# Attention values with V as the stationary operand, padded to the full array, and probabilities scaled before they are transposed

### What does this kernel compute?

```python
sim = jnp.einsum('bhid,bjd->bhij', q, k) * SCALE
sim = sim + attn_bias              # then the causal mask and the padding mask
attn = jax.nn.softmax(sim, axis=-1)
out = jnp.einsum('bhij,bjd->bhid', attn, v)
out = out.transpose(0, 2, 1, 3).reshape(b, n, HEADS * DIM_HEAD)
return ln(out @ Wout, g_out)
```

### What does the change do?

V is stored twice, each copy 128 columns wide with zeros in the half of the other head of a pair. It becomes the stationary operand, and the transposed probabilities of 128 or 256 queries move. The two heads of a pair accumulate into one group in `bank_pv`, which comes out transposed already; ScalarE copies it to `oT`. The transposition of the outputs and its turns in `bank_m` go. VectorE scales each head's probabilities by the inverse sums ahead of the transposition. `probT` has four buffers instead of two.

```diff
-            def values(h, b):
...
-                pt, o = probT[:, h % 2, :], (h % 4) * DH
-                out0 = bank_pv[:, o:o + DH]
-                out1 = bank_pv[:, 4 * DH + o:4 * DH + o + DH]
-                nc.tensor.matmul(out0, pt[:, 0:P], val[:, 0, :], start=True, stop=True)
-                nc.tensor.matmul(out1, pt[:, P:2 * P], val[:, 0, :], start=True, stop=False)
-                nc.tensor.matmul(out1, pt[:, 2 * P:3 * P], val[:, 1, :], start=False, stop=True).then_inc(pv_done, 1)
-
-            def o_transposes(g, bo, b, has):
...
+            def values(g, b):
+                n = b * PAIRS + g
+                pe.wait_ge(pt_copied, 2 * n + 2)
...
+                wait(pe, o_copied, n)
+                first, second = (probT[:, (2 * g + j) % 4, :] for j in range(2))
+                pv = bank_pv[:, 0:S]
+                nc.tensor.matmul(pv, val[:, 0, 0, :], first[:, 0:S], start=True, stop=False)
+                nc.tensor.matmul(pv, val[:, 0, 1, :], second[:, 0:S], start=False, stop=False)
+                nc.tensor.matmul(pv[:, P:S], val[:, 1, 0, :], first[:, S:S + P], start=False, stop=False)
+                nc.tensor.matmul(pv[:, P:S], val[:, 1, 1, :], second[:, S:S + P], start=False,
+                                 stop=True).then_inc(pv_done, 1)
...
             def copy_o(g, b, has):
-                copy_m(f"OT{g}", b, has,
-                       oT[:, 2 * g:2 * g + 2, :].rearrange("p j (t s) -> p (j t) s", t=T)).then_inc(m_free, 1)
+                act.wait_ge(pv_done, b * PAIRS + g + 1)
...
+                nc.scalar.activation(oT[:, g, :].rearrange("p (t s) -> p t s", t=T),
+                                     each_reversed(bank_pv[:, 0:S]),
+                                     ACT.Copy).then_inc(o_copied, 1)
...
-            def normalise_values(g, b):
-                dve.wait_ge(pv_done, b * HEADS + 4 * g + 4)
-                V.reciprocal(r_sum[:], s_sum[:, :, 4 * g:4 * g + 4]).then_inc(sum_ready, 1)
...
+            def invert_sums(h, b):
+                dve.wait_ge(e_ready, b * HEADS + h + 1)
+                V.reciprocal(r_sum[:, h % 4, :], s_sum[:, :, h]).then_inc(sum_ready, 1)
+
+            def normalise(h, b):
+                dve.wait_ge(sum_ready, b * HEADS + h + 1)
+                for t, (at, w) in enumerate(((SB0, P), (SB1, S))):
+                    i = V.tensor_scalar(prob[:, h % 4, at:at + w], prob[:, h % 4, at:at + w],
+                                        r_sum[:, h % 4, t:t + 1], None, ALU.mult)
+                i.then_inc(p_ready, 1)
...
                     ahead = h + LEAD
+                    if att and ahead - 1 < HEADS:
+                        invert_sums(ahead - 1, b)
...
                     if att and ahead < HEADS:
                         score_min(ahead, b)
...
+                    if att and ahead - 1 < HEADS:
+                        normalise(ahead - 1, b)
```

More of the change, by code:

```diff
@@ L55 @@
 REL = S + P
-M_ALL = [("QP2", "att"), ("QP3", "att"), ("XT", "pre"), ("Q0", "pre"), ("OT3", "moe"), ("Q1", "pre"), ("WO", "moe"),
-         ("Q2", "pre"), ("QP4", "att"), ("QP5", "att"), ("Q3", "pre"), ("KV", "pre"), ("OT0", "att"), ("QP6", "att"),
-         ("QP7", "att"), ("OT1", "att"), ("QP0", "pre"), ("KT", "pre"), ("QP1", "pre"), ("OT2", "att")]
+M_ALL = [("QP2", "att"), ("QP3", "att"), ("XT", "pre"), ("Q0", "pre"), ("WO", "moe"), ("Q1", "pre"), ("Q2", "pre"),
+         ("QP4", "att"), ("QP5", "att"), ("Q3", "pre"), ("KV", "pre"), ("QP6", "att"), ("QP7", "att"), ("QP0", "pre"),
+         ("KT", "pre"), ("QP1", "pre")]
 Q_AT = {1: 0, 2: 1, 3: 2, 5: 3}
@@ L121, in each_reversed @@
 def each_reversed(ap):
-    return bass.AP(ap.tensor, ap.offset + P - 1, [list(ap.ap[0]), [P, 4], [-1, P]])
+    return bass.AP(ap.tensor, ap.offset + P - 1, [list(ap.ap[0]), [P, ap.free_size() // P], [-1, P]])
 def wait(eng, sem, value):
@@ L191, in build @@
         kn = sb("kn", [P, T, P])
-        val = sb("val", [P, T, DH])
+        val = sb("val", [P, T, 2, P])
         kT_hi, kT_lo = sb("kT_hi", [P, SW], F32R), sb("kT_lo", [P, SW], F32R)
@@ L197, in build @@
         s_min, s_sum = sb("s_min", [P, 4, T]), sb("s_sum", [P, T, HEADS])
-        probT = sb("probT", [P, 2, 3 * P])
-        r_sum = sb("r_sum", [P, T, 4])
-        on = sb("on", [P, 2, T, 4 * DH])
+        probT = sb("probT", [P, 4, 3 * P])
+        r_sum = sb("r_sum", [P, 4, T])
         oT = sb("oT", [P, PAIRS, S])
@@ L223, in build @@
         stage_head = later[:, 0:HEAD]
-        cond_rep = on[0:DH].rearrange("p a t d -> p (a t d)").rearrange("p (b n) -> p b n", b=B)
+        cond_rep = probT[0:DH].rearrange("p a s -> p (a s)")[:, 4 * P:4 * P + B * P].rearrange("p (b n) -> p b n", b=B)
         stage = [hid[:, 0:PIECE], hid[:, PIECE:2 * PIECE]]
@@ L291, in build @@
         batch_bias, mask_ready, half_bias = sem("batch_bias"), sem("mask_ready"), sem("half_bias")
-        s_full, s_read, p_ready = sem("s_full"), sem("s_read"), sem("p_ready")
-        pt_full, pt_copied, pv_done, on_ready = sem("pt_full"), sem("pt_copied"), sem("pv_done"), sem("on_ready")
+        s_full, s_read, e_ready, p_ready = sem("s_full"), sem("s_read"), sem("e_ready"), sem("p_ready")
+        pt_full, pt_copied, pv_done, o_copied = sem("pt_full"), sem("pt_copied"), sem("pv_done"), sem("o_copied")
         yn_ready = sem("yn_ready")
@@ L396, in p_transposes @@
                 nc.tensor.transpose(bank_pt[:, 2 * P:3 * P], p[:, SB1 + P:SB1 + 2 * P], ident).then_inc(pt_full, 1)
-            def values(h, b):
-                n = b * HEADS + h
-                pe.wait_ge(pt_copied, n + 1)
-                if h == 0:
+            def values(g, b):
+                n = b * PAIRS + g
+                pe.wait_ge(pt_copied, 2 * n + 2)
+                if g == 0:
                     pe.wait_ge(val_ready, b + 1)
-                if h % 4 == 0:
-                    wait(pe, on_ready, b * GROUPS + h // 4)
-                pt, o = probT[:, h % 2, :], (h % 4) * DH
-                out0 = bank_pv[:, o:o + DH]
-                out1 = bank_pv[:, 4 * DH + o:4 * DH + o + DH]
-                nc.tensor.matmul(out0, pt[:, 0:P], val[:, 0, :], start=True, stop=True)
-                nc.tensor.matmul(out1, pt[:, P:2 * P], val[:, 0, :], start=True, stop=False)
-                nc.tensor.matmul(out1, pt[:, 2 * P:3 * P], val[:, 1, :], start=False, stop=True).then_inc(pv_done, 1)
-            def o_transposes(g, bo, b, has):
[L414 to L420, removed]
+                wait(pe, o_copied, n)
[6 more added lines that the diff above has]
+                                 stop=True).then_inc(pv_done, 1)
             def out_projection(b, has):
                 take_m("WO", b, has)
+                pe.wait_ge(o_copied, b * PAIRS)
                 for t in range(T):
@@ L541, in turn @@
                     if moe and h == 2:
-                        o_transposes(3, m, b, has)
-                    if moe and h == 3:
                         out_projection(b, has)
@@ L563, in turn @@
                     if moe and h == 0:
-                        values(HEADS - 1, m)
+                        values(PAIRS - 1, m)
                     if moe and 6 < h < 6 + X0:
@@ L581, in turn @@
                         expert_down(h - 7, m)
-                    if att and h == 1:
-                        values(h - 1, b)
                     if pre and h in Q_AT:
@@ L588, in turn @@
                     if att and h == 6:
-                        values(h - 1, b)
+                        values(h // 2 - 1, b)
                     if moe and h == 6:
@@ L593, in turn @@
                         gate_up(0, m)
[L594 to L597, removed]
+                    if att and h >= 2 and h % 2 == 0 and h != 6:
+                        values(h // 2 - 1, b)
             def hidden_transposes(layer):
@@ L672, in copy_m @@
                 wait(act, m_full, u + 1)
-                src = each_reversed(bank_m[:]) if name[0:2] in ("QP", "OT") else bank_m[:, 0:dst.free_size()]
+                src = each_reversed(bank_m[:]) if name[0:2] == "QP" else bank_m[:, 0:dst.free_size()]
                 if scale is None:
@@ L692, in copy_o @@
             def copy_o(g, b, has):
-                copy_m(f"OT{g}", b, has,
-                       oT[:, 2 * g:2 * g + 2, :].rearrange("p j (t s) -> p (j t) s", t=T)).then_inc(m_free, 1)
+                act.wait_ge(pv_done, b * PAIRS + g + 1)
+                if g == 0 and has["moe"]:
+                    act.wait_ge(m_full, m_use("WO", b, has) + 1)
+                nc.scalar.activation(oT[:, g, :].rearrange("p (t s) -> p t s", t=T),
+                                     each_reversed(bank_pv[:, 0:S]),
+                                     ACT.Copy).then_inc(o_copied, 1)
             def copy_x(b, has):
@@ L724, in exps @@
                                              bias=s_min[:, h % 4, t:t + 1], accum_out=s_sum[:, t, h:h + 1])
-                i.then_inc(p_ready, 1)
+                i.then_inc(e_ready, 1)
             def copy_pt(h, b):
@@ L729, in copy_pt @@
```

(36 more changed lines are left out.)

### What does the profiler show before the change?

The page is one execution under the profiler, slowest core; times in us unless marked ns, Lnnn a source line. Parts: engine busy times, 40 slices in busy tenths (PEclk is TensorE's granted clock), DMA queues, the critical chain, the costliest instruction groups (busy, mean ns, idle before and its releaser), DMA issues.

```text
span 657.3 us, 13520 instructions
## 1 busy us (share of the span) xinstructions
PE 579.8 (88%) x4580; PEld 551.6 (84%) x4580; DVE 432.1 (66%) x1713; ACT 349.0 (53%) x991; POOL 335.0 (51%) x412
## 2 busy tenths in 40 slices
PE   1628939899999999999999999999999999997974
PEld 1327828799999999999999899999999999996964
DVE  5475433277766786778667876777777776764852
ACT  2114847666755666556756675566556655521210
POOL 2479899748454674558364926493639500000011
PEclk9999987999999999999999999999999999996977
DMA  6070020100000000000000000000000000000000
GB/s 181 13 277 1 21 71 27 34 1 1 2 1 2 2 10 1 1 2 1 9 2 1 1 11 1 1 1 10 1 1 2 9 2 1 1 9 0 1 9 8
DMA packets 9075, 12.04 MB, mean 18 GB/s; under 512 B 664, under 2 KB 7080, under 8 KB 8880
## 3 DMA queue, kind: packets, MB, share of 16 engines
q1 hardware_dynamic: 9008, 11.19, 5.4%
HBM read 10.11 MB, written 1.07 MB: 17 GB/s over the span
## 4 chain that ended last, share of the span: by engine, by line
PE 50%; DVE 17%; POOL 17%; issue 8%; ACT 7%; DMA 1%; DVEq 0%; POOLq 0%; ACTq 0%; SPq 0%
POOL rn L847 7%; PE bank_m L426 4%; PE bank_d L500 4%; DVE hid L1162 4%; PE bank_d L525 3%; PE bank_pv L411 2%; PE bank_pv L410 2%; PE bank_s L385 2%; POOL bias_b L265 2%; PE bank_pv L409 2%; PE bank_g L357 2%; PE bank_s L386 2%; PE bank_m L372 2%; PE bank_g L359 2%; PE bank_g L358 2%
## 5 line engine op out<-in xcount | busy, mean ns | idle before, releaser
L723 ACT ACTIVATE prob<-prob,s_min 128x129 f32<-128x129 f32 (+1 forms) x256 | 114.1, 448 | 64.6 <-DVE s_min L995 64.6
L265 POOL TENSOR_TENSOR bias_b<-bias_all,mask_row 128x257 f32<-128x257 f32 x120 | 85.1, 709 | 64.4 <-DVE mask_row L1040 64.4
L995 DVE CUSTOM_DVE_ANT_0 prob<-bank_s,bias_b 128x129 f32<-128x129 f32 (+1 forms) x256 | 81.0, 354 | 13.0 <-issue 12.8
L385 PE MATMUL bank_s<-kT_hi,qT 128*128 128x130 f32 (+1 forms) x256 | 76.6, 324 | 6.2 <-DVE s_min L995 3.6
L847 POOL TENSOR_TENSOR rn<-ss,minus_half 128x35 f32<-128x35 f32 x8 | 47.8, 5981 | 59.6 <-DVE ss L1067 59.6
L500 PE MATMUL bank_d<-down,hid 128*128 128x128 f32 x576 | 76.8, 276 | 1.2 <-DVE acc L1185 1.0
L732 ACT ACTIVATE probT<-bank_pt 128x384 f32<-128x384 f32 x128 | 62.1, 485 | 26.1 <-PE bank_pt L396 26.1
L386 PE MATMUL bank_s<-kT_lo,qT 128*128 128x130 f32 (+1 forms) x256 | 72.9, 285 | 0.0
L500 PEld LDWEIGHTS bank_d<-down,hid 128*128 128x128 f32 x576 | 70.0, 192 | 2.5 <-DVE acc L1185 2.5
L1162 DVE SCALAR_TENSOR_TENSOR hid<-act_g,bank_g 128x512 f32<-128x512 f32 x72 | 49.1, 682 | 27.8 <-ACT act_g L742 27.1
L1171 DVE TENSOR_TENSOR hid<-hid,bank_u 128x512 f32<-128x512 f32 x96 | 63.8, 665 | 3.3
(11 more groups left out here) (185 smaller groups left out, 1685.4 us busy)
## 6 DMA issues: line engine op xcount, KB each, us to landing
hid<-in_split SPq DMA_DIRECT2D x9, 295.0 KB, 2.8
bias_all<-bias_by_distance SPq DMA_DIRECT2D x4, 512.0 KB, 5.9
down<-in_down SPq DMA_DIRECT2D x1, 1984.0 KB, 12.1
out<-norm SPq DMA_DIRECT2D x8, 128.0 KB, 1.8
x_sb<-in_x SPq DMA_DIRECT2D x1, 896.0 KB, 9.4
bias_b<-in_split SPq DMA_DIRECT2D x1, 584.0 KB, 5.0
oT<-in_rows SPq DMA_DIRECT2D x1, 384.0 KB, 5.4
oT<-in_rows SPq DMA_DIRECT2D x1, 320.0 KB, 4.2
```

The source lines that it names most:

```text
L265: engine.tensor_tensor(bias_b[:, h, SB1:SB1 + S + 1], bias_all[:, h, :], mask_row[:, SB1:SB1 + S + 1], ALU.add)
L385: nc.tensor.matmul(dst, q[:, t * P:(t + 1) * P], kT_hi[:, at:at + w], start=True, stop=False)
L723: i = nc.scalar.activation(p[:, at:at + w], p[:, at:at + w], ACT.Exp, scale=-1.0, bias=s_min[:, h % 4, t:t + 1], accum_out=s_sum[:, t, h:h ...
L995: i = V.tensor_tensor_reduce(out=prob[:, h % 4, at:at + w], in0=bank_s[h % 2][:, at:at + w], in1=bias_b[:, h, at:at + w], scale=1.0, scala ...
```

### What were the times without the change?

| | before |
|---|---|
| median of 3 executions | 659.98 us (656.56 to 660.57) |
| the profiled execution, its time / its span | 659.42 / 657.3 us |
| TensorE matmul busy | 579.8 us, 88% |
| TensorE weight load busy | 551.6 us, 84% |
| VectorE busy | 432.1 us, 66% |
| ScalarE busy | 349.0 us, 53% |
| GpSimd busy | 335.0 us, 51% |
| mean granted TensorE clock | 0.966 of full speed |
| chain that ended last | PE 50%, DVE 17%, POOL 17%, issue 8%, ACT 7%, DMA 1% |

### What did the forecast say?

The prediction took TensorE as the bound, busy 62.43 of 64 us. It added 24 us of TensorE waits for hidden layers, less 6 saved, so 18 more and 678 us, range 654 to 704.

### Faster or slower?

The kernel now needs 9.1% more time.

The change made the kernel slower: 719.21 us (median, 716.1 to 720.18) against 659.24 us, a ratio of 1.0907 (95% interval 1.0858 to 1.0957). The profiled execution took 719.7 us, of which 717.9 are its span.

A forecast was written before the change was run, and what follows sets the result against it.

The forecast's parts named there:

- VectorE's scalings cost more than TensorE saves: Across eight batches, TensorE waiting on VectorE was to cost 24 us against 6 saved; slower by over 1% had chance 0.68.
- A small gain elsewhere: On TensorE, new value matmuls, dropped output transpositions and less waiting were together to save 6 us.
- the sum: The forecast's arithmetic for the whole kernel: 24 us of added TensorE waiting, less 6 saved, so 18 more and 678 us.
- 2 from the new matmuls against the lost transpositions: On TensorE, new value matmuls add 9.6 us over 64 pairs, dropped output transpositions free 11.5 us: net 2 us saved.
- shorter waits: Waits for the normalised outputs and the way to the output projection were to shrink, saving perhaps 4 us.
- The estimate of 1.33 us for a pair's values: TensorE's new group of 256, 256, 128 and 128 columns takes 1.33 us, 0.15 more, if 256 columns cost twice 128.
- The shorter way to the output projection: Between attention's values and output projection, a shorter path was to save part of perhaps 4 us.
- TensorE waits for hidden layers some 3 us more in each of eight batches: VectorE, wanting 56 to 63 of 64 us in order, delivers experts' hidden layers late: 24 us in all.
- VectorE's added work: Probability scalings and small reciprocals add 13 to 19 us per batch on VectorE, less 2.8 us of eliminations shed.
- The slow duration of 0.75 us: A 128-column VectorE operation takes 0.34 us at best, 0.75 in the median, the slow value while GpSimd worked on SBUF.

### Why was the prediction right in its direction and wrong in its size?

The forecast was 678 us, with a range of 654 to 704; measured were 719.2.

**That VectorE's scalings cost more than TensorE saves: right.** With the projection's old order, scaling the probabilities on VectorE costs 37.8 us (657.4 to 695.2 us).

**A small gain elsewhere: right in kind, too large in the sum.** The sum took off 6 us: 2 from the new matmuls against the lost transpositions, and perhaps 4 from shorter waits. With the scalings left out and the order put back, the kernel took 657.4 us, 2.4 us below the kernel before. The shorter waits did not come: that for the normalised outputs, 2.8 us in the whole run before, is gone, but the waits for hidden layers went from 5.8 to 8.9 us. The estimate of 1.33 us for a pair's values, from twice the cost of 128 columns, met mostly 1.22 to 1.34 us in the trace.

**"The shorter way to the output projection" as a saving: wrong, and this is the step that took the time out of the range.** The sum had it among the 4 us of shorter waits saved; it cost some 25. The diff moves the output projection one step earlier on TensorE and leaves the instruction that empties its PSUM bank one step later on VectorE. TensorE's next use of that bank, in the same step, then waits for VectorE to finish the step, and that waits for matmuls of the same step. Before, VectorE waited 2.6 us for the projection in a full turn (one batch's pass through the 16 steps), and TensorE did not wait for VectorE to take its result. After, TensorE stood still for 3.5 us in each of five full turns and then ran in part at the lower clock of 1.2 GHz (granted clock 0.57 of full speed over 4 us), some 5 us together. With the order alone put back the kernel took 695.2 us instead of 719.2: 24.0 us of the 60.0 us lost. With the scalings left out the same order costs 25.9 us, so the added scalings are not what makes this wait. Who frees the bank, and in which step, stands in the diff. Without the move, at 695.2 us, the time lies within the range forecast.

**"TensorE waits for hidden layers some 3 us more in each of eight batches": the right engine, mostly the wrong buffer, and too small.** VectorE's added work was sized well: 88 us over eight batches are 11.0 a batch, where 13 to 19 less 2.8 had been worked out. But the scalings cost 37.8 us, not 24. In the traces with and without them, both with the old order, TensorE's waits for hidden layers are 14.4 against 8.9 us in the whole run, 5.5 us more. Its waits for the sum of the experts' outputs are 19.3 against 1.0 us, 18.3 more, and this wait was no term of the sum. A full turn mostly takes 74.4 us with scalings and the old order, and 68.3 without them: 6 us, not 3.

Of the 41 us by which the forecast fell short, some 24 are thus the projection's move, 14 the scalings (37.8 against 24) and 4 the savings (2.4 against 6).

**The slow duration of 0.75 us taken as one of two prices: half right.** The prediction saw that a scaling is slow while GpSimd works in SBUF. It did not see that this is a wait for GpSimd's instructions to end, at any width measured: two scalings of 2 columns took 2.21 us beside two GpSimd instructions of 1.29 and 1.05 us, and all 62 pairs of over 0.6 us, of 128, ended 0.02 to 0.16 us after a GpSimd instruction did. One single scaling took 4.32 us, through six GpSimd instructions in a row. Scalings cut to 2 columns still cost 25.6 us of the 37.8; in a form that also puts out a sum, which was never slowed, they cost 10.0. The Trainium skill, "SBUF — State Buffer", section "Who interferes with whom", states that a VectorE instruction in a two-port mode and GpSimd exclude each other for whole instructions, and that tensor_scalar can take such a mode but "not the form that also writes out its accumulator". The traces agree: 214 to 4320 ns in the plain form, 201 to 216 in the other.

The main cause of the measured outcome is thus two costs that add up: some 37 us from scaling the probabilities in VectorE's order, of which at least 12 are waits for GpSimd, and some 25 us from the output projection's move ahead of the instruction that empties its bank. The rest of the change saves 2 us.

Open is how the scalings' other 26 us, or fewer, divide between columns and instructions in the plain form. In the form that also puts out a sum, scalings of 2 columns with the readings of their sums cost 10.0 us and full width another 15.8. Moving VectorE's emptying of the bank one step earlier as well was not tried.

### What carries over to other kernels?

When a diff moves work to an earlier step on one engine, follow its buffer to the instruction that frees it, and see in which step of which in-order engine that stands; a wait there can need work that comes after the move. Before adding work on SBUF alone to VectorE, look at what GpSimd does in the same steps: the price of a narrow instruction can be the rest of a long GpSimd one, or of several in a row. Busy time that fits in an engine's gaps (77% here) does not mean that it costs nothing, since in-order work delays what stands behind it.

### What did the runs show of the hardware?

After a wait of 3.5 us in an otherwise full stream of matmuls the granted clock was 0.57 of full speed over the next 4 us, where it had been 1.00; by the rows at either level this cost another 1.6 us per turn. The form of tensor_scalar that puts out a sum takes 0.33 to 0.48 us for 128 and 256 columns, and 0.08 us to read the sum out, whether GpSimd works or not. A plain scaling of two columns takes 0.21 us at best and took 4.32 us once, while GpSimd ran six instructions in a row.
